# A graph layer's edge scores: wide products with A2 into the bank of the turned edges, and one rank product per matrix

**Profiler page.** The page is one execution under the profiler, slowest core; times in us unless marked ns, Lnnn a source line. Parts: engine busy times, 40 slices in busy tenths (PEclk is TensorE's granted clock), DMA queues, the critical chain, the costliest instruction groups (busy, mean ns, idle before and its releaser), DMA issues. The chain is left out here.

```text
span 6927.3 us, 143976 instructions
## 1 busy us (share of the span) xinstructions
PE 5054.0 (73%) x35480; PEld 3962.6 (57%) x35865; DVE 4155.2 (60%) x11136; ACT 2801.9 (40%) x6463; POOL 3203.7 (46%) x3406
## 2 busy tenths in 40 slices
PE   7554556766677777777777777777777778999988
PEld 3433444555555555555565555555555555778888
DVE  7444444555555555555555555555555556889998
ACT  4222222333333333343343343444334333357777
POOL 3655565555555555555555555555555551000000
PEclk9777777888888888888888888888888889999999
DMA  6566646666666655465565555556555556899998
GB/s 192 160 193 190 204 143 184 192 189 189 193 187 188 197 159 155 147 174 166 163 181 167 169 173 163 174 173 172 165 169 171 169 166 172 219 247 259 259 268 237
DMA packets 1964810, 1288.09 MB, mean 186 GB/s; under 512 B 638970, under 2 KB 1857185, under 8 KB 1964700
## 3 DMA queue, kind: packets, MB, share of 16 engines
q1 hardware_dynamic: 1780245, 838.11, 47.1%
q0 software_dynamic: 154752, 435.99, 17.2%
q10 hardware_dynamic: 29704, 12.84, 0.7%
HBM read 716.22 MB, written 570.23 MB: 186 GB/s over the span
## 5 line engine op out<-in xcount | busy, mean ns | idle before, releaser
L1218 POOL DMA_INDIRECT slots<-rows,slot_i x3224 | 3112.0, 965 | 2508.4 <-ACT rows L1357 1255.8
L1277 PE MATMUL ps_row<-win,mixed 128*128 128x256 f32 x5840 | 1580.1, 416 | 216.8 <-ACT rows L1357 120.2
L1357 ACT ACTIVATE rows<-ps_row 128x512 f32<-128x512 f32 x1460 | 880.7, 603 | 1715.0 <-remote 1123.9
L838 DVE TENSOR_SCALAR onehot<-ps_ls,part 128x512 bf16<-128x512 bf16 x654 | 315.1, 482 | 1864.3 <-ACT raised L792 789.6
L1277 PEld LDWEIGHTS ps_row<-win,mixed 128*128 128x128 f32 x5840 | 1147.1, 209 | 416.3 <-ACT rows L1357 182.4
L819 ACT ACTIVATE low<-ps_z 128x512 f32<-128x512 f32 x882 | 528.6, 599 | 1586.1 <-remote 749.1
L1248 PE MATMUL ps_e<-ident,edges 128*128 128x128 f32 x3224 | 588.6, 311 | 371.6 <-ACT mixed L1346 139.5
L1248 PEld LDWEIGHTS ps_e<-ident,edges 128*128 128x128 f32 x3224 | 473.3, 163 | 609.7 <-issue 345.8
L751 PE MATMUL ps_z<-onehot,q_bits 128*128 128x512 bf16 x2261 | 713.9, 417 | 108.9 <-issue 94.8
L764 PE MATMUL ps_ls<-mid,a_at 128*32 128x128 f32 x5232 | 351.8, 323 | 587.0 <-issue 500.1
L847 DVE TENSOR_TENSOR mid<-low,ps_z 128x512 f32<-128x512 f32 x882 | 601.3, 682 | 143.6 <-ACT low L819 92.1
(11 more groups left out here) (209 smaller groups left out, 6651.6 us busy)
## 6 DMA issues: line engine op xcount, KB each, us to landing
u_rows<-slots SPq DMA_DIRECT2D x1176, 258.0 KB, 3.3
edges<-edge_attr_dram SPq DMA_DIRECT2D x403, 256.0 KB
v_own<-slots SPq DMA_DIRECT2D x392, 258.0 KB, 3.7
q_bits<-qb_tab SPq DMA_DIRECT2D x882, 96.0 KB, 3.2
slots<-no_row SPq DMA_DIRECT2D x98, 528.0 KB
slots<-rows,slot_i POOLq DMA_INDIRECT x3224
early_v<-slots SPq DMA_DIRECT2D x196, 258.0 KB
slots<-no_row SPq DMA_DIRECT2D x98, 396.0 KB
```

The lines of the kernel that those rows point to most:

```text
L1218: pool.indirect_dma_start(slots_tab[h], bass.IndirectOffsetOnAxis(slot_i[:, u, j:j + 1], 0), rows[:, u, j, :], None).then_inc(scattered[u] ...
L1277: last = pe.matmul(bank[:, j % 2, :], mixed[:, u % 2, j, :], win[:, u, :], start=True, stop=True)
L1357: nc.scalar.activation(rows[:, u, 2 * k:2 * k + 2, 0:2 * U0].rearrange("p j (a c) -> p j a c", a=2)[:, :, :, 0:D], row_bank(s, k).rearrang ...
```

**Old kernel.**

| what | value |
|---|---|
| median of three runs | 6936.67 us |
| the profiled execution, and its span | 6929.04 us, 6927.3 us |
| busy over the span | PE 73%, VectorE 60%, GpSimd 46%, ScalarE 40% |
| granted TensorE clock, mean | 0.862 |
| stretch 4500 to 5600 us: busy PE, VectorE, ScalarE, GpSimd | 814.68, 621.21, 438.43, 592.78 us |
| same stretch: granted clock, mean busy share of the DMA engines | 0.87, 0.59 |
| a 128x512 copy on ScalarE (line 1357), mean of one | 603 ns |

**Computes.**

```python
h = relu(layernorm(x))                                   # 12500 x 128
q, k, v = h @ Wq + bq, h @ Wk + bk, h @ Wv + bv
eh = edge_features @ We + be                             # 412500 x 128
attn_in = concatenate([q[src], k[tgt], eh], axis=-1)
hmid = leaky_relu(attn_in @ A1 + b1, 0.2)                # edges x 128
scores = leaky_relu(hmid @ A2 + b2, 0.2)                 # edges x 8 heads
w = softmax(scores.mean(axis=-1), axis=0)                # over all edges
out = segment_sum(w[:, None] * v[tgt], src, num_segments=12500)
y = h @ Wn + bn + out
return x + layernorm(y) * gamma + beta
```

**Change tried.** A batch's heads: one product per unit instead of one per unit and 128 slots, always with the first of the four copies of A2, into a strip of 32 partitions and 512 columns. They are written to the bank of the turned edges' second half, after ScalarE has copied that half; the next second half is turned after ScalarE has read the heads, and so it moves behind the rank. `raised` and `kept` become one 128x512 tile (`raised0`, which also serves as `share` ahead of the scores), the bias step moves ahead of the unit's scaling, the edge sums become four products of 4 columns, and the taking of the scores reorders them. One-hots no longer wait for the bias step. For the rank, VectorE adds the `fours` to `eights`, and TensorE makes one product per matrix instead of two.

```diff
         def batch_heads(pe, o, i, k):
             pe.wait_ge(o.mid_ready, i * o.units + k + 1)
-            for n in range(k // BATCH * BATCH, k + 1):
-                last = heads(pe, o, i, n)
+            first = k // BATCH * BATCH
+            if past_unit(o, i, first - 1):
+                pe.wait_ge(o.raised_ready, batch_at(o, i, k))
+            for n in range(first, k + 1):
+                m = n - first
+                last = pe.matmul(o.ps_s[m * COLS:(m + 1) * COLS, :], a2_at[:, 0, :],
+                                 o.mid[:, n % o.mid.shape[1], :, :].rearrange("p c e -> p (c e)"), start=True, stop=True,
+                                 skip_group_check=True)
             return last
+        def batch_sums(pe, o, i, k):
+            at = k // BATCH * BATCH * UNIT
+            pe.wait_ge(o.kept_ready, batch_at(o, i, k) + 1)
+            for c in range(UNIT):
+                last = pe.matmul(o.ps_sum[:, P + at + c * BATCH:P + at + (c + 1) * BATCH], o.kept[:, c * P:(c + 1) * P],
+                                 same_edge[:, 0:BATCH], start=False, stop=True, skip_group_check=True)
+            return last
...
-            nc.scalar.activation(o.raised[:], o.ps_s[:, 0:P], ACT.Identity, bias=b2_at[:, 0:1]).then_inc(o.raised_ready, 1)
+            nc.scalar.activation(o.raised[:], o.ps_s[:, 0:o.raised.shape[1]], ACT.Identity, bias=b2_at[:, 0:1]).then_inc(o.raised_ready, 1)
...
-            if o.inside and past_unit(o, i, k - 2) and ended(o, i, k - 2):
-                dve.wait_ge(o.raised_ready, batch_at(o, *ended(o, i, k - 2)) + 1)
...
-            ps_s0 = ps_ls[:, 2 * P:]
+            ps_s0 = ps_e[:, 1, :, :].rearrange("p k e -> p (k e)")
...
-                       raised=tmp("raised0", [P, P]), kept=tmp("kept0", [P, P]),
+                       raised=raised0, kept=raised0,
...
-                    def turn_half(s, u, b):
+                    def turn_half(s, u, b, batch=None):
...
+                        if batch is not None:
+                            pe.wait_ge(o.raised_ready, batch_at(o, *batch) + 1)
...
-                        pe.wait_ge(fours_ready, s + 1)
+                        pe.wait_ge(eights_ready, s + 1)
...
-                        for j in range(2):
-                            pe.matmul(ps_rank[:, 0:NBK], before_b[:], fours[:, u % 2, j, :], start=(j == 0), stop=False,
-                                      skip_group_check=True)
...
+                        pe.matmul(ps_rank[:, 0:NBK], before_b[:], eights[:, u % 2, :], start=True, stop=False, skip_group_check=True)
...
-                    def unit(i, k):
+                    def unit(s, i, k):
                         if ended(o, i, k - 1):
+                            pe.wait_ge(feats_ready, s * 2 + 2)
                             batch_heads(pe, o, *ended(o, i, k - 1))
...
                         if more:
-                            turn_half(s + 1, v, 1)
                             if closes(early):
                                 sum_early(s + 1, early[1], early[2])
                             rank(s + 1, v)
+                            i, k = units[0]
+                            turn_half(s + 1, v, 1, ended(o, i, k - 1))
...
                     def unit(i, k):
-                        scale_z(act, o, i, k)
                         if ended(o, i, k - 1):
                             raise_heads(act, o, *ended(o, i, k - 1))
+                        scale_z(act, o, i, k)
...
-                        nc.vector.tensor_tensor(fours[:, u % 2, :, :], twos[:, 0:2, :], twos[:, 2:HALF, :], ALU.add).then_inc(fours_ready, 1)
+                        nc.vector.tensor_tensor(fours[:], twos[:, 0:2, :], twos[:, 2:HALF, :], ALU.add).then_inc(fours_ready, 1)
+                        dve.wait_ge(fours_ready, s + 1)
+                        nc.vector.tensor_tensor(eights[:, u % 2, :], fours[:, 0, :], fours[:, 1, :], ALU.add).then_inc(eights_ready, 1)
```

More of the change, by code:

```diff
@@ L770, in batch_heads, with take_batch @@
             pe.wait_ge(o.mid_ready, i * o.units + k + 1)
-            for n in range(k // BATCH * BATCH, k + 1):
-                last = heads(pe, o, i, n)
-            return last
+            first = k // BATCH * BATCH
[6 more added lines that the diff above has]
+                                 skip_group_check=True)
+            return last
+        def batch_sums(pe, o, i, k):
[5 more added lines that the diff above has]
+            return last
+        def take_batch(dve, o, i, k):
+            n, at = batch_size(o, i, k), k // BATCH * BATCH * UNIT
+            return nc.vector.tensor_copy(score[:, bass.ds(i * (o.units * UNIT) + (o.first * UNIT + at), n * UNIT)].rearrange("p (m c) -> p m c", c=UNIT),
+                                         o.ps_sum[:, P + at:P + at + BATCH * UNIT].rearrange("p (c m) -> p m c", m=BATCH)[:, 0:n, :])
         def sum_heads(pe, o, i, k):
@@ L790, in raise_heads @@
             if past_unit(o, i, first - 1):
-                act.wait_ge(o.kept_ready, batch_at(o, i, k))
-            nc.scalar.activation(o.raised[:], o.ps_s[:, 0:P], ACT.Identity, bias=b2_at[:, 0:1]).then_inc(o.raised_ready, 1)
+                if o.inside:
+                    act.wait_ge(o.sum_made, sum_count(o, i, first - 1))
+                else:
+                    act.wait_ge(o.kept_ready, batch_at(o, i, k))
+            nc.scalar.activation(o.raised[:], o.ps_s[:, 0:o.raised.shape[1]], ACT.Identity, bias=b2_at[:, 0:1]).then_inc(o.raised_ready, 1)
         def keep_heads(dve, o, i, k):
@@ L797, in keep_heads @@
             dve.wait_ge(o.raised_ready, batch_at(o, i, k) + 1)
-            if past_unit(o, i, first - 1):
+            if not o.inside and past_unit(o, i, first - 1):
                 dve.wait_ge(o.sum_made, sum_count(o, i, first - 1))
@@ L807, in take_scores @@
             if o.inside:
-                nc.vector.tensor_copy(score[:, at], o.ps_sum[:, P:P + w]).then_inc(o.scored, 1)
+                for k in range(0, units_left(o, i), BATCH):
+                    op = take_batch(dve, o, i, k)
+                op.then_inc(o.scored, 1)
             else:
@@ L868, in gnn_layer @@
             bkt_all = tmp("bkt_all", [P, NG, PER], U8)
-            share = tmp("share", [P, SEG, PER])
+            raised0 = tmp("raised0", [P, UNIT * P])
+            share = raised0[:].rearrange("p (g j) -> p g j", j=PER)
             edges = tmp("edges", [P, UNROLL, PER, P])
@@ L873, in gnn_layer @@
             twos = tmp("twos", [P, HALF, NBK], BF16)
-            fours = tmp("fours", [P, 2, 2, NBK], BF16)
+            fours = tmp("fours", [P, 2, NBK], BF16)
+            eights = tmp("eights", [P, 2, NBK], BF16)
             held = tmp("held", [P, PER, NBK + PER])
@@ L894, in gnn_layer @@
                        low=tmp("low0", [P, 1, UNIT, P]), mid=tmp("mid0", [P, BATCH, UNIT, P]),
-                       raised=tmp("raised0", [P, P]), kept=tmp("kept0", [P, P]),
+                       raised=raised0, kept=raised0,
                        ps_lo=ps_ls[:, 0:2 * P].bitcast(BF16).rearrange("p (a c e) -> p a c e", a=1, c=UNIT),
-                       ps_z=psum("ps_z0", [P, 1, UNIT, P]), ps_s=ps_s0, ps_sum=ps_s0,
+                       ps_z=psum("ps_z0", [P, 1, UNIT, P]), ps_s=ps_s0, ps_sum=ps_ls[:, 2 * P:],
                        u_in=[sem(f"u_in0_{r}") for r in range(RING)],
@@ L918, in gnn_layer @@
             fours_ready = sem("fours_ready")
+            eights_ready = sem("eights_ready")
             full_ready = sem("full_ready")
@@ L1251, in rank @@
                     def rank(s, u):
-                        pe.wait_ge(fours_ready, s + 1)
+                        pe.wait_ge(eights_ready, s + 1)
                         if at_least(s, 1):
                             pe.wait_ge(based, s)
-                        for j in range(2):
-                            pe.matmul(ps_rank[:, 0:NBK], before_b[:], fours[:, u % 2, j, :], start=(j == 0), stop=False,
-                                      skip_group_check=True)
-                        for j in range(2):
-                            last = pe.matmul(ps_rank[:, NBK:2 * NBK], ones_b[:].to_broadcast([P, P]), fours[:, u % 2, j, :], start=False,
-                                             stop=(j == 1), skip_group_check=True)
+                        pe.matmul(ps_rank[:, 0:NBK], before_b[:], eights[:, u % 2, :], start=True, stop=False, skip_group_check=True)
+                        last = pe.matmul(ps_rank[:, NBK:2 * NBK], ones_b[:].to_broadcast([P, P]), eights[:, u % 2, :], start=False, stop=True,
+                                         skip_group_check=True)
                         return last
@@ L1294, in unit @@
                         if ended(o, i, k - 2):
-                            sum_heads(pe, o, *ended(o, i, k - 2))
+                            batch_sums(pe, o, *ended(o, i, k - 2))
                         make_z(pe, o, i, k).then_inc(unit_made, 1)
@@ L1315, in both @@
                         for n in units[:late]:
-                            unit(*n)
```

(5 more changed lines are left out.)

**Effect.** Change in run time: +3.4%.

The changed kernel takes 7170.08 us (median of 8 runs, 7146.04 to 7184.57) against 6936.26 us of the kernel before (8 runs): a ratio of 1.0339, 95% interval 1.032 to 1.0359. It is slower by 3.4 per cent; its profiled execution spans 7153.7 us at a mean granted clock of 0.857.

The account below looks back on a forecast made before the run. TensorE's fixed order of work was taken as the limit; a net 2.45 us a batch over 163.5 batches gave 400 us, taken as 370 after some loss to the scatters: 6565 us, range 6320 to 6830.

Parts of the forecast that it names:

- a stall of TensorE's own: Heads of one four-unit batch on TensorE: 6.65 us for 32 records busy 67 ns each, delaying rows for ScalarE and GpSimd.
- TensorE's fixed sequence: Turned edges, rows, score units and heads in one order, read as the limit; groups take about 14.2 us each.
- the scatters as a floor: GpSimd's scatters, the nearest floor: 2225 us of the 4100, about 10.2 us a group with the pauses between.
- Wide heads: TensorE's head products, 4 of 512 columns for 16 of 128: taken at 2.7 us a batch, 4.0 saved.
- The edge sums: On TensorE behind the heads: from 2 records to 8 at 175 ns each, +1.05 us a batch.
- The bias step and the wait of the turned half: ScalarE's bias step grows from 0.36 to 0.60 us, ahead of the scaling; the turned second half waits: about 0.6 us more.
- VectorE's larger leaky step and added sum: A fourfold leaky step and one more add per group on VectorE: about 0.4 us that reaches the path.
- The rank: TensorE's rank saves two products a group: a gain of about 0.5 us a batch.
- The prediction's way to be slower: Wide products keep the stall and the shared bank makes TensorE wait: added 1.5 us a batch, about 7180 us; chance 0.10.

**Why the prediction was wrong.**

It forecast 6565 us, a gain of 370, and the kernel lost 234 (7170.08 against 6936.26 us).

**The step that failed.** The prediction read the 6.65 us that the sixteen narrow head products of a batch span as a stall of TensorE's own, of which wide products would save 4.0 us a batch on the path that sets the end. That batch was a long one, too: the mean over 1500 to 5600 us is 4.65 us, from which the 2.7 us taken for wide products would save 1.95. The span did shrink, from 4.65 us to 1.05, and further than forecast: 3.6 us in each of 163.5 batches, about 589 us of TensorE's time. None of it came back as such, since that time was not the products' to give. While GpSimd issues indirect scatters one behind the other, TensorE's semaphore signals arrive late, by up to some 9 us, and TensorE soon trickles, one record at a time. Without scatters the signals came 14 ns after the modelled end; once five scatters of a run had started, none came at once.

Two runs show that this was the heads' span. With GpSimd waiting after each pair of scatters, the unchanged narrow products took 1.01 us a batch, though the whole kernel took 9430.08 us. With three quarters of the head products left out of the kernel before, the time was 1.0017 of it (0.9992 to 1.0041). Nor does the time follow the span elsewhere: with the rank part alone the heads span 6.11 us at 0.9962, and with only VectorE's constant row moved to SBUF 2.91 us at 1.0015. "Issue" ahead of single records meant neither slow products nor slow issue.

**What made it slower.** The loss comes from what the change puts behind the heads: larger steps, and a bank that the heads share with the turned edges. With both undone, wide heads in a bank of their own and the steps at their old size, the kernel took 0.9609 of the time before (6675.38 against 6941.85 us, VectorE's constant row in SBUF). That is a gain, and not by the shorter span, which gave nothing where it was shortened alone; no run shows what it comes from. One candidate is a wait of VectorE's one-hots for the bias step, 695.3 us in 1500 to 5600 us of the kernel before, which the change takes out.

The engines work in a ring: signals let go, ScalarE's copies and TensorE's next unit, VectorE's slot numbers, GpSimd's next eight scatters. In the changed kernel GpSimd's wait for slot numbers rose from 176.5 to 661.2 us in 1500 to 5600 us. Its pause ahead of the fifth scatter of the heads' groups fell from 3.98 to 1.08 us, and the one ahead of the other groups rose from 1.40 to 6.35 us (groups 216 to 391). An account that suggests itself is that the closed pause had let the unit's signal through, and that this signal now falls into an unbroken run of eight scatters and is held until its end. The traces fit it in part: of the units' signals 27 per cent came at once, and 38 before. But it is not shown as the cause of the loss. With three quarters of the head products left out of the kernel before, the pauses moved in the same way and only 22 per cent came at once, at an unchanged time; in the run at 0.9609 it was 27 per cent. And an added wait of GpSimd ahead of the fifth scatter, meant to let the signal through, made the changed kernel slower still (1.0564).

Two parts of the change lengthen the ring, and the runs price both. Where a difference crosses chips, the ratio to the kernel before on each chip is only an estimate of it:

- The larger steps behind the heads. The bias step takes 699 ns instead of 362, the leaky step 684 instead of 285, the edge sums 1.12 us of TensorE a batch (154.9 us over 138 batches) instead of 0.35. Put back at their old size they return 2.1 of the 3.4 points by the ratios (1.0339 to 1.0128, two chips). Where the heads have a bank of their own they are worth 0.9 (0.9701 to 0.9609, one chip).
- The bank shared with the turned second half, and the order that it forces: the turned half waits for the bias step (306.9 us, 2.2 us a batch), which stands ahead of the unit's scaling. A bank of its own is worth 2.8 points by the ratios (0.9985 to 0.9701, two chips, VectorE's constant row in SBUF in both), and 1.0 by the times themselves (6804.14 to 6732.05 us).

One more run speaks against the added work as such. With VectorE's constant row moved from PSUM to SBUF and the change otherwise whole, the time is 0.9985 of the kernel before, with the wait for slot numbers at 321.3 us; the same move does nothing to the kernel before (1.0015, the same chip). So how much the larger steps and the shared bank cost hangs on the timing of the ring. Why the move is so favourable under the change stays open: the scatters' own records grow from 966 to 1048 ns with it, but no run separates that from VectorE's side.

**The limit.** The prediction named TensorE's fixed sequence as the limit and the scatters as a floor that was still far, 10.2 us of a group's 14.2 (its rows give 10.1). The two are coupled: scatters hold TensorE's signals while they run, so TensorE's sequence is no limit apart from them.

**The terms of the sum.**

- Wide heads, taken at 2.7 us a batch between bounds of 1 and 4.2: measured 1.05, so four strips do work at once. The Trainium skill, "TensorE: Matmul & The Clock Gate", section "Measured speedup vs the span model", gives a pack of column tiles about the length of one product and some 4 ns per further tile; the trace shows the same form with a larger step, the four strips' records starting 6 to 7 ns apart.
- The edge sums, +1.05 us a batch: +0.77 busy (0.35 to 1.12).
- The bias step and the wait of the turned half, 0.6 us: 0.34 us of bias step (the forecast took 0.60 us for it, and it measured 0.70), and 2.2 us a batch of waiting.
- VectorE's larger leaky step and added sum, 0.4 us a batch on the path: the leaky step alone grew by 0.40 us (285 to 684 ns) and the added sum takes 0.21 us a group; how much of it reaches the path no run shows.
- The rank, a gain of 0.5 us a batch: alone it gives 20 us in all (0.9962), 0.12 us a batch over 163.5 batches.
- The one-hots' wait for the bias step, which the change takes out, is not in the sum (695.3 us of VectorE's idle time).

**The other side.** The prediction's way to be slower, wide products that keep the stall and a shared bank that makes TensorE wait, at 7180 us, hit the time to 10 us, by luck. Half of its condition held: TensorE does wait for the bank, but the wide products stall no longer. Its price, 1.5 us a batch, was for the added work, and what that work costs hangs on the ring's timing (with the moved row the whole change stands at 0.9985).

**What to carry to other kernels.**

Before a gap on an engine is booked as a cost, see whether the time goes when the work goes: leave most of that work out, and if the kernel's time stays, the gap belongs to something else. Where an engine's consumers start microseconds after its modelled ends, or the profile calls their waits "remote", compare the semaphore events with those ends, and look for what runs in every such window. A loop whose engines wait on each other in a ring has a rhythm, in which a shorter step can close one pause and open another at no gain; count the pauses by their place in the loop before and after, since sums over an engine hide this.

**What the runs showed of the hardware.**

- Runs of GpSimd's indirect scatters hold TensorE's semaphore signals. In the kernel before, 0.32 to 0.35 of the signals came at once in the stretches with scatters, and all of them where none ran; once four scatters of a run had started, 0.06. With a wait after every pair of scatters, 95 per cent of the units' signals came at once instead of 38. Held signals came together, two rows' signals about 59 ns apart, at the median 1.2 us after a run of four and 1.9 us after a run of eight. Some came within a run, and what lets those through was not found. Which path the two engines share no run here shows, and neither whether it is GpSimd's issuing or the scatters' DMA traffic.
- VectorE's reading of a constant row from SBUF instead of PSUM made the scatters' records 8 per cent longer (965 to 1041 ns in the kernel before, 966 to 1048 in the changed one) and left the step it feeds most at its length (974 against 976 ns in the kernel before, 128x792 one-hot).
- How much is held does not by itself set the time: 22 per cent of the units' signals came at once at 1.0017 of the kernel before, and 27 per cent both at 1.0339 and at 0.9609.
